# Row sums of the exponentials: an fp32 matmul on TensorE, or a store and a permuted load through DRAM

## The chip, the cores and the metric

The kernel runs on one core of a Trainium2 chip. The metric is the device time of one execution in microseconds (us). TensorE is called PE here, VectorE DVE, ScalarE ACT, GpSimd POOL and SyncE SP; SP issues most of the DMAs. "PEld" is the loading of weights into PE, which overlaps its matmuls.

## The reference

There are 4096 rows (nodes) of 256 features, and a 4096 x 4096 matrix adj. Everything is float32.

```python
agg = adj @ x;  x = layernorm(x + relu(agg @ W.T + b))        # first layer
q, k, v = x @ Wq.T + bq, x @ Wk.T + bk, x @ Wv.T + bv          # second layer
a = q @ k.T / sqrt(256) + adj + adj
x = layernorm(x + softmax(a, axis=-1) @ v)
```

The softmax of a row needs the sum of the 4096 exponentials of that row. The kernel multiplies the unnormalised exponentials with v, and divides by this sum at the end.

## The kernel before, in words

**Stages.** The first stage (0 to about 377 us) computes the first layer. A short middle stage projects its result. The attention stage (about 453 us to the end) goes through 32 tiles of 128 query rows. Only the attention stage has to do with the change.

**One tile t of the attention stage.** The 4096 keys are four chunks c of 1024 columns, eight pieces of 512 columns.

1. PE computes the scores (`score`, three passes of split operands, lines 414 to 416) into four PSUM banks.
2. DVE adds adj and finds the maximum (`add_adj`, line 974); `whole_max` (984 to 991) makes the bias `exp_bias` of the exponential.
3. ACT computes the exponentials in place (`exp`, line 748). Its accumulator writes the sum of each chunk to `row_sum_of[:, slot, c]`: 128 partitions by 4 floats for a tile.
4. SP moves the exponentials of a chunk with four SBUF to SBUF transfers from `scores` to `dealt` (`deal`, line 361). DVE transposes them in 32 x 32 blocks (`transpose_p`, line 998) into `pT`. Dealing and transposing in blocks put the query rows of the attention product in another order than those of the scores.
5. ACT rounds each piece of `pT` to its high part (`pT_hi_part`, line 755). The low part of even pieces is POOL's (line 1248), that of odd pieces DVE's (`pT_lo`, line 835). PE multiplies both with v (`attend`, lines 587 and 592) into `o_bank`.
6. Because the row order differs, the four chunk sums of each row must be moved to the partition in which the row stands in `o_bank`. `move_sums` (line 575) does that with one fp32 matmul of a 128 x 128 permutation matrix, `to_tile`, and the 128 x 4 sums; the trace shows it as two matmuls and two weight loads. The result goes to `t_bank[slot]` in PSUM. `invert_sum` on DVE (lines 1011 and 1013) adds the four and takes the reciprocal. `residual` (1022, 1026) uses it a step later.

**The order of the work.** Every engine runs a list written out by hand, in program order, with semaphores between engines. There are two copies (slots) of `scores`, `row_sum_of`, `inv_sum`, `o_bank` and so on. A step for tile t stands on PE as: scores of tile t+1, chunks 0 and 1; product of tile t-1, pieces 4 to 7; scores of t+1, chunks 2 and 3; `move_sums(t)`; product of tile t, pieces 0 to 3. On DVE a step for tile t is:

```python
pT_lo(t - 1, 2); transpose_p(t - 1, 3); add_adj(*ahead, 0); pT_lo(t - 1, 3)
add_adj(*ahead, 1); transpose_p(t, 0); pT_lo(t, 0); transpose_p(t, 1)
residual(*behind); residual_stats(*behind); pT_lo(t, 1)
add_adj(*ahead, 2); add_adj(*ahead, 3)       # ahead is tile t + 1
whole_max(t + 1, 1 - slot); invert_sum(t, slot); transpose_p(t, 2)
```

SP's list for tile t is `feed`: the deals of its four chunks, and between and behind them loads of z (the queries), of the residual rows, and of adj for the tiles ahead. `adj_ring` holds two chunks of adj, so SP waits (on `s_ready`) until DVE has added a chunk before it loads over it. Its last two entries are `load_adj(t + 2, 0)` and `load_adj(t + 2, 1)`; the second waits for DVE's last `add_adj` of tile t + 1.

The functions in full, with the line numbers of the profile:

Of the kernel before, what the change touches and what calls it, by code (L numbers as in the profile page):

```python
# [32 lines left out]
N, D, P = 4096, 256, 128  # L33
TILES = N // P
# [7 lines left out]
SC = 4  # L42
# [3 lines left out]
QUADS = P // S  # L46
# [14 lines left out]
F32 = mybir.dt.float32  # L61
F32R = mybir.dt.float32r
I32 = mybir.dt.int32
ALU = mybir.AluOpType
# [3 lines left out]

def two_layers(nc, xT, x, adjT, adj, w0T, wq, wk, wvT, b0, bq, bk, bv, eye, to_tile_in, out):
    z_dram = nc.dram_tensor("z_scratch", (TILES, P, 2, HALVES, P), F32, kind="Internal").ap()  # L70
# [52 lines left out]

    to_tile = little("to_tile", [P, P])
    resid = little("resid", [P, 2, D])
# [19 lines left out]
    exp_bias = little("exp_bias", [P, 2, 1])  # L145
    row_sum_of = little("row_sum_of", [P, 2, SC])
    row_sum = little("row_sum", [P, 1])
    inv_sum = little("inv_sum", [P, 2, 1])

    with ExitStack() as ctx:  # L150
# [3 lines left out]
        def sem(name):  # L154
            return ctx.enter_context(nc.semaphore(name))
# [65 lines left out]
        pv_done = sem("pv_done")  # L221
        sum_moved = sem("sum_moved")
        sum_found = sem("sum_found")
# [36 lines left out]
        def _(sp):  # L260
# [20 lines left out]
            sp.dma_start(bk_col[:, :], bk).then_inc(const_loaded, 16)  # L281
            sp.dma_start(to_tile[:, :], to_tile_in).then_inc(const_loaded, 16)
            for slot in range(2):
# [71 lines left out]
            def deal(t, slot, c, quarters=(0, 2, 1, 3)):  # L355
# [4 lines left out]
                for a in quarters:  # L360
                    sp.dma_start(dealt[a * S:(a + 1) * S, c % DR],
                                 scores[:, slot, c * SCW + a * AW:c * SCW + (a + 1) * AW]).then_inc(p_dealt[c], 16)

            def feed(i, slot, again, ahead=2, first=False):

                t = 2 * i + slot
                deal(t, slot, 0)
                if ahead >= 2:
                    sp.wait_ge(s_product, SB * (t + 1))
                    sp.dma_start(z_tile[:, slot].bitcast(F32), z_dram[t + 2]).then_inc(z_loaded[slot], 16)  # L370
                if again:
                    sp.wait_ge(o_read, t - 1)
                    sp.dma_start(resid[:, slot], x1b_dram[t]).then_inc(x1b_loaded[slot], 16)
                deal(t, slot, 1)
                if ahead >= 1:
                    sp.wait_ge(s_ready, SB * (t + 1) + 2)
                    load_adj(t + 1, 2)
                if not first:
                    deal(t, slot, 2)
                if ahead >= 1:  # L380
                    sp.wait_ge(s_ready, SB * (t + 1) + 4)
                    load_adj(t + 1, 3)
                if first:
                    deal(t, slot, 2)
                deal(t, slot, 3)
                if ahead >= 2:
                    for c in range(AR):
                        sp.wait_ge(s_ready, SB * (t + 1) + 2 * c + 6)
                        load_adj(t + 2, c)

            feed(0, 0, False, first=True)
# [9 lines left out]
            deal(TILES - 1, 1, 2)  # L401
            deal(TILES - 1, 1, 3)
            sp.wait_ge(ln_done, 2 * TILES - 1)
            sp.dma_start(out[TILES - 2], normed[:, 0, :]).then_inc(last_stored, 16)
# [6 lines left out]
        def _(pe):  # L411
# [44 lines left out]
            pe.wait_ge(w_loaded, 48)  # L456
            pe.wait_ge(const_loaded, 80)
            for h in range(HALVES):
# [111 lines left out]

            def move_sums(t, slot):

                pe.wait_ge(p_ready, SC * (t + 1))
                need(pe, sum_found, t - 1)
                pe.matmul(t_bank[slot][:, 0:SC], to_tile[:, :], row_sum_of[:, slot, :],
                          start=True, stop=True).then_inc(sum_moved, 1)

            def attend(i, slot, c, chunks=1):
# [22 lines left out]
            def step(i, slot):  # L601

                t = 2 * i + slot
                behind, ahead = (i - 1 + slot, 1 - slot), (i + slot, 1 - slot)
                score(*ahead, 0)
                score(*ahead, 1)
                attend(*behind, 2, chunks=2)
                score(*ahead, 2)
                score(*ahead, 3)
                move_sums(t, slot)  # L610
                attend(i, slot, 0, chunks=2)

            def first_step():

                score(0, 1, 0)
                pe.wait_ge(zv_ready, 4 * (GROUPS - 1) + HALVES)
                project_v(GROUPS // 2 - 1, 1, False, o_bank)
                for c in range(1, SC):
                    score(0, 1, c)
                pe.wait_ge(zv_ready, 4 * GROUPS)  # L620
                attend(0, 0, 0)
                move_sums(0, 0)
                attend(0, 0, 1)

            def last_steps(i):

                score(i, 1, 0)
                score(i, 1, 1)
                attend(i - 1, 1, 2)
                score(i, 1, 2)  # L630
                score(i, 1, 3)
                attend(i - 1, 1, 3)
                attend(i, 0, 0)
                move_sums(2 * i, 0)
                for c in range(1, SC):
                    attend(i, 0, c)
                attend(i, 1, 0)
                move_sums(2 * i + 1, 1)
                for c in range(1, SC):
                    attend(i, 1, c)  # L640
# [10 lines left out]
        def _(act):  # L651
# [105 lines left out]

            def step(t, slot):

                exp(t, slot, 0)  # L760
                for c in range(2 * PP, 3 * PP):
# [16 lines left out]
            with act.Fori(1, TILES // 2 - 1) as i:  # L778
                step(2 * i, 0)
                step(2 * i + 1, 1)  # L780

# [4 lines left out]
            def deal_half(c):  # L786
# [4 lines left out]
                for a in (2, 3):  # L791
                    act.dma_start(dealt[a * S:(a + 1) * S, c % DR],
                                  scores[:, 1, c * SCW + a * AW:c * SCW + (a + 1) * AW]).then_inc(p_dealt[c], 16)

            exp(TILES - 2, 0, 0)
            hi_at_end(TILES - 3, 2)
# [3 lines left out]
            exp(TILES - 2, 0, 3)  # L800
            hi_at_end(TILES - 2, 0)
            exp(TILES - 1, 1, 0)
            deal_half(0)
# [12 lines left out]
        def _(dve):  # L816
# [191 lines left out]

            def invert_sum(t, slot):
                dve.wait_ge(sum_moved, t + 1)  # L1010
                dve.tensor_reduce(row_sum[:, :], t_bank[slot][:, 0:SC], AX_X, ALU.add).then_inc(sum_found, 1)
                dve.wait_ge(sum_found, t + 1)
                dve.reciprocal(inv_sum[:, slot, :], row_sum[:, :]).then_inc(sum_inverted, 1)
# [21 lines left out]
            def step(i, slot):  # L1035
# [16 lines left out]
                whole_max(t + 1, 1 - slot)  # L1052
                invert_sum(t, slot)
                transpose_p(t, 2)
# [17 lines left out]
            def step_before_last(i):  # L1072
# [17 lines left out]
                transpose_p(t, 3, turned_at_end[t, 3], after=2)  # L1090
                invert_sum(t, 0)
                pT_lo(t, 2, turned_at_end[t, 2])

            def last_step(i):
# [18 lines left out]
                lo(2)  # L1113
                invert_sum(t, 1)
                newton_here(t - 1, 0, 0)
# [51 lines left out]
        def _(pool):  # L1167
            pool.wait_ge(const_loaded, 80)

# [170 lines left out]
```

## Times and profile before

| | |
|---|---|
| time, three runs | 1167.34 us median, 1167.19 to 1170.33 |
| profiled execution: its own time | 1168.12 us |
| its span | 1166.4 us |
| granted PE clock, mean | 0.999 |
| PE busy | 1153.8 us, 99% of the span |
| PEld, DVE busy | 1003.7 us (86%), 847.3 us (73%) |
| ACT, POOL busy | 479.7 us (41%), 603.1 us (52%) |
| DMA queue of SP (q1) | 73.7% of the time of 16 DMA engines |

Shares over the whole span hide that the engines work in rounds. In the attention stage one tile takes 22.26 us (two successive `invert_sum` stand at 779.94 and at 802.15 us; the distance varies by a few hundredths). What ends an engine's idle time within a round tells which engine paces it.

### The profile page before, as it was taken

What the parts mean: (1) busy time and instruction counts of PE and PEld (TensorE: products, weight loads), DVE (VectorE), ACT (ScalarE), POOL (GpSimd) and SP (SyncE); (2) the same over time, 40 slices, a digit from 0 to 9 for tenths busy, and PEclk for the clock granted to TensorE, in tenths of its full rate; (3) what the DMA queues carried; (4) which work ended last, traced back from release to release, by engine and by line L of the source; (5) the groups of instructions that cost most, each with busy time, mean ns of one, the idle gap of its engine ahead of it and who ended that gap; (6) DMA issues with size and microseconds to landing.
All of it is one profiled execution on the core that took longest, in us unless ns stands there. A gap on an engine that the chain in (4) does not pass through costs nothing. (4 is left out here: it accounts for less than half of the span.)

```text
span 1166.4 us, 23011 instructions
## 1 busy us (share of the span) xinstructions
PE 1153.8 (99%) x6276; PEld 1003.7 (86%) x6276; DVE 847.3 (73%) x1649; ACT 479.7 (41%) x725; POOL 603.1 (52%) x1072
## 2 busy tenths in 40 slices
PE   9999999999999999999999999999999999999996
PEld 9888888888888898888888888888888888888885
DVE  7665665665656676787887877877877778778786
ACT  6433343343343353353443353344344344334343
POOL 0287777777777740354443453444444444444334
PEclk9999999999999999999999999999999999999999
DMA  8666667667665688999887887788788888788874
GB/s 265 224 214 232 220 218 232 218 223 232 215 235 189 190 249 229 213 217 220 222 217 211 203 224 208 204 219 215 203 213 219 210 210 219 208 208 219 208 197 74
DMA packets 152953, 249.28 MB, mean 214 GB/s; under 512 B 16544, under 2 KB 111520, under 8 KB 152928
## 3 DMA queue, kind: packets, MB, share of 16 engines
q1 hardware_dynamic: 147840, 236.12, 73.7%
q0 software_dynamic: 4512, 12.33, 3.2%
q10 hardware_dynamic: 576, 0.52, 0.3%
q8 instruction: 12, 0.20, 0.1%
q14 instruction: 13, 0.11, 0.0%
HBM read 160.83 MB, written 20.97 MB: 156 GB/s over the span
## 5 line engine op out<-in xcount | busy, mean ns | idle before, releaser
L1248 POOL TENSOR_TENSOR pT_split<-pT,pT_split 128x512 fp32r<-128x512 f32 x125 | 162.3, 1298 | 338.0 <-ACT pT_split L755 337.3
L587 PE MATMUL o_bank<-rhs_split,pT_split 128*128 128x512 f32 x1024 | 247.3, 393 | 0.0
L755 ACT ACTIVATE pT_split<-pT 128x512 fp32r<-128x512 f32 x250 | 144.2, 624 | 249.2 <-DVE pT L998 164.1
L835 DVE TENSOR_TENSOR pT_split<-pT,pT_split 128x512 fp32r<-128x512 f32 x125 | 158.0, 1264 | 113.7 <-ACT pT_split L755 110.9
L477 PE MATMUL o_bank<-rhs_split,a_split 128*128 128x512 f32 x1024 | 238.5, 390 | 0.0
L477 PEld LDWEIGHTS o_bank<-rhs_split,a_split 128*128 128x128 f32 x1024 | 190.1, 188 | 38.1
L587 PEld LDWEIGHTS o_bank<-rhs_split,pT_split 128*128 128x128 f32 x1024 | 189.4, 188 | 38.1 <-ACT pT_split L755 0.4
L685 ACT ACTIVATE a_split<-a_raw 128x1024 fp32r<-128x1024 f32 x128 | 135.3, 1061 | 208.3 <-DMA a_raw<-in_adjT 161.9
L748 ACT ACTIVATE scores<-scores,exp_bias 128x1024 f32<-128x1024 f32 x128 | 146.0, 1142 | 164.1 <-DVE exp_bias L991 164.1
L414 PE MATMUL s_pair<-x1T_split,z_tile 128*128 128x512 f32 x512 | 200.0, 391 | 0.0
L415 PE MATMUL s_pair<-x1T_split,z_tile 128*128 128x512 f32 x512 | 199.9, 390 | 0.0
L416 PE MATMUL s_pair<-x1T_split,z_tile 128*128 128x512 f32 x512 | 199.2, 389 | 0.0
L974 DVE CUSTOM_DVE_ANT_0 scores<-s_pair,adj_ring 128x512 f32<-128x512 f32 x252 | 160.9, 680 | 8.0 <-DMA adj_ring<-in_adj 4.5
L998 DVE STREAM_TRANSPOSE pT<-dealt 128x1024 f32<-128x1024 f32 x125 | 155.3, 1243 | 12.2 <-DVE pT_split L835 2.8
L835 DVE TENSOR_TENSOR a_split<-a_raw,a_split 128x1024 fp32r<-128x1024 f32 x128 | 148.5, 1221 | 1.2 <-ACT a_split L685 1.2
L592 PEld LDWEIGHTS o_bank<-rhs_split,pT_split 128*128 128x128 f32 x1024 | 132.0, 191 | 8.9 <-DVE pT_split L835 1.8
L592 PE MATMUL o_bank<-rhs_split,pT_split 128*128 128x256 f32 x1024 | 134.1, 283 | 2.9 <-DVE pT_split L835 1.6
L482 PEld LDWEIGHTS o_bank<-rhs_split,a_split 128*128 128x128 f32 x1024 | 127.2, 192 | 2.6
L482 PE MATMUL o_bank<-rhs_split,a_split 128*128 128x256 f32 x1024 | 128.0, 283 | 0.0
L416 PEld LDWEIGHTS s_pair<-x1T_split,z_tile 128*128 128x128 f32 x512 | 96.1, 188 | 20.4
L414 PEld LDWEIGHTS s_pair<-x1T_split,z_tile 128*128 128x128 f32 x512 | 96.4, 188 | 18.4
L415 PEld LDWEIGHTS s_pair<-x1T_split,z_tile 128*128 128x128 f32 x512 | 96.4, 188 | 17.7
(113 smaller groups left out, 1080.2 us busy)
## 6 DMA issues: line engine op xcount, KB each, us to landing
a_raw<-in_adjT SPq DMA_DIRECT2D x128, 512.0 KB, 6.0
dealt<-scores SPq DMA_DIRECT2D x508, 128.0 KB, 3.5
adj_ring<-in_adj SPq DMA_DIRECT2D x126, 512.0 KB, 4.7
z_scratch<-z_stage SPq DMA_DIRECT2D x32, 256.0 KB, 3.4
z_tile<-z_scratch SPq DMA_DIRECT2D x32, 256.0 KB, 4.2
x_raw<-in_xT SPq DMA_DIRECT2D x8, 512.0 KB, 4.3
resid<-in_x SPq DMA_DIRECT2D x32, 128.0 KB, 2.2
x_scratch<-normed POOLq DMA_DIRECT2D x32, 128.0 KB, 2.3
```

Source lines behind the costliest of these rows:

```text
L414: pe.matmul(bank, left(HI), right(HI), start=first, stop=False)
L415: pe.matmul(bank, left(HI), right(LO), start=False, stop=False)
L416: return pe.matmul(bank, left(LO), right(HI), start=False, stop=last)
L477: pe.matmul(o_bank[slot][:, :], a_split[:, slot, c, HI, j * P:(j + 1) * P], rhs_split[:, jt, :, :], start=(jt == 0), stop=False)
L482: done = pe.matmul(o_bank[slot][:, D:2 * D], a_split[:, slot, c, LO, j * P:(j + 1) * P], rhs_split[:, jt, HI, :], start=False, stop=(jt == ...
L587: pe.matmul(o_bank[slot][:, :], pT_split[:, piece % 4, HI, k, :], rhs_split[:, piece * GT + k, :, :], start=(piece == 0 and k == 0), stop= ...
L592: done = pe.matmul(o_bank[slot][:, D:2 * D], pT_split[:, piece % 4, LO, k, :], rhs_split[:, piece * GT + k, HI, :], start=False, stop=(pie ...
L748: act.activation(s, s, ACT.Exp, bias=exp_bias[:, slot, :], scale=2.0, accum_out=row_sum_of[:, slot, c:c + 1]).then_inc(p_ready, 1)
L835: return dve.tensor_tensor(out, whole, hi.bitcast(F32), ALU.subtract)
L974: dve.tensor_tensor_reduce(out=scores[:, slot, c * SCW:(c + 1) * SCW] .rearrange("p (a n) -> p a n", a=QUADS)[:, :, b * P:(b + 1) * P], in ...
L998: dve.transpose(turned[:, :, :].rearrange("p w (q i) -> p q w i", q=QUADS), dealt[:, c % DR].rearrange("p q (w i) -> p q w i", i=S)).then_ ...
L1248: pool.tensor_tensor(pT_split[:, PP * c % 4, LO], turned[:, 0:GT], pT_split[:, PP * c % 4, HI].bitcast(F32), ALU.subtract).then_inc(pT_lo_ ...
```

## The change

The matmul `move_sums` goes, with the matrix `to_tile` and its load. Instead SP stores `row_sum_of` of the tile to a scratch tensor in DRAM right behind the last deal (`store_sums`), and later loads it back with the query rows permuted on the DRAM side (`load_sums`), into a new SBUF tile `sums_moved`. `load_sums` waits for the store to have landed; it stands behind the two loads of adj at the end of `feed`. `invert_sum` now waits for this load and reads `sums_moved` in SBUF, not PSUM; its place in DVE's list stays. ACT waits, ahead of the exponentials of a tile, for the store of the tile two before it.

```diff
@@ SP
+            def store_sums(t, slot):
+                sp.dma_start(sums_dram[t], row_sum_of[:, slot]).then_inc(sum_stored[slot], 16)
+            def load_sums(i, slot):
+                sp.wait_ge(sum_stored[slot], 16 * (i + 1))
+                need(sp, sum_found, 2 * i + slot - 1)
+                sp.dma_start(sums_moved[:, slot], sums_dram[2 * i + slot].rearrange("(s a) c -> a s c", a=QUADS)
+                             ).then_inc(sum_loaded[slot], 16)
@@ SP, feed
                 deal(t, slot, 3)
+                store_sums(t, slot)
                 if ahead >= 2:
                     for c in range(AR):
                         sp.wait_ge(s_ready, SB * (t + 1) + 2 * c + 6)
                         load_adj(t + 2, c)
+                load_sums(i, slot)
@@ PE
-            def move_sums(t, slot):
-                pe.wait_ge(p_ready, SC * (t + 1))
-                need(pe, sum_found, t - 1)
-                pe.matmul(t_bank[slot][:, 0:SC], to_tile[:, :], row_sum_of[:, slot, :],
-                          start=True, stop=True).then_inc(sum_moved, 1)
...
                 score(*ahead, 3)
-                move_sums(t, slot)
                 attend(i, slot, 0, chunks=2)
@@ ACT
-            def step(t, slot):
+            def step(t, slot, stored=0):
+                need(act, sum_stored[slot], 16 * stored)
                 exp(t, slot, 0)
@@ DVE
-            def invert_sum(t, slot):
-                dve.wait_ge(sum_moved, t + 1)
-                dve.tensor_reduce(row_sum[:, :], t_bank[slot][:, 0:SC], AX_X, ALU.add).then_inc(sum_found, 1)
+            def invert_sum(i, slot):
+                t = 2 * i + slot
+                dve.wait_ge(sum_loaded[slot], 16 * (i + 1))
+                dve.tensor_reduce(row_sum[:, :], sums_moved[:, slot, :], AX_X, ALU.add).then_inc(sum_found, 1)
```

In the last two tiles the same pair stands behind the last deal of each tile (tile 31: `store_sums(TILES - 1, 1)` and at once `load_sums`), with no load of adj between.

SP's queue at the end of a step, in the loop over the tiles, stood so before (`dealt` is chunk 3 of tile t, `adj_ring` are chunks 0 and 1 of adj for tile t + 2):

```order
L361 DMA dealt<-scores 32x4x256 [waits p_ready]
L361 DMA dealt<-scores 32x4x256 x3
L388 REGISTER_ALU
L325 ISA [waits s_ready]
L325 DMA adj_ring<-in_adj 128x1024
```

And now, to the loop's branch (`sums_scratch` is the DRAM tensor):

```order
L362 DMA dealt<-scores 32x4x256 [waits p_ready]
L362 DMA dealt<-scores 32x4x256 x3
L366 ISA
L366 DMA sums_scratch<-row_sum_of 128x4
L400 REGISTER_ALU
L326 ISA [waits s_ready]
L326 DMA adj_ring<-in_adj 128x1024
L400 REGISTER_ALU
...
L326 DMA adj_ring<-in_adj 128x1024
L372 DMA sums_moved<-sums_scratch 128x1x4 [waits sum_found,sum_stored1]
L406 REGISTER_ALU
```

The store came in between the last deal and the first load of adj, and the load of the sums behind the second load of adj, with a wait for the store.

DVE's list at the end of the same step, before:

```order
L988 SCALAR_TENSOR_TENSOR row_max<-chunk_max,c_all 128x1
L991 TENSOR_TENSOR exp_bias<-c_all,row_max 128x1 [waits max_shifted]
L1011 TENSOR_REDUCE row_sum<-t_bank 128x1 [waits sum_moved]
L1013 RECIPROCAL inv_sum<-row_sum 128x1 [waits sum_found]
L249 REGISTER_ALU
L998 STREAM_TRANSPOSE pT<-dealt 128x4x8x32 [waits p_dealt2,pT_lo_dve,pT_lo_pool]
```

And now:

```order
L995 SCALAR_TENSOR_TENSOR row_max<-chunk_max,c_all 128x1
L998 TENSOR_TENSOR exp_bias<-c_all,row_max 128x1 [waits max_shifted]
L1019 TENSOR_REDUCE row_sum<-sums_moved 128x1 [waits sum_loaded1]
L1021 RECIPROCAL inv_sum<-row_sum 128x1 [waits sum_found]
L251 REGISTER_ALU
L1005 STREAM_TRANSPOSE pT<-dealt 128x4x8x32 [waits p_dealt2,pT_lo_dve,pT_lo_pool]
```

Nothing moved on DVE; what the reduction waits for is another semaphore, and behind it stands the transpose of chunk 2.

## Rows read from the trace of the kernel before

**Rows 1.** The page: busy time of each engine.
```profile
PE 1153.8 (99%) x6276; PEld 1003.7 (86%) x6276; DVE 847.3 (73%) x1649; ACT 479.7 (41%) x725; POOL 603.1 (52%) x1072
```
**Rows 2.** Stretches: us, busy PE, PEld, DVE, ACT, POOL, clock, DMA share, GB/s.
```profile
690.00:890.00 200.00, 200.00 (x1026) 171.35 (x1026) 156.60 (x325) 83.30 (x144) 89.96 (x162) 1.00 0.81 212
1112.00:1166.00 54.00, 44.40 (x241) 37.99 (x239) 39.75 (x89) 20.59 (x36) 21.85 (x34) 0.98 0.59 132
```
**Rows 3.** Timeline of PE around move_sums: start, us, engine, line, what, count.
```profile
776.59 0.39 PE L416 MATMUL s_pair<-x1T_split,z_tile 128*128 128x512 f32 x1
776.82 0.28 PE L575 MATMUL t_bank<-row_sum_of,to_tile 128*128 128x4 f32 x2
776.95 2.31 PE L587 MATMUL o_bank<-rhs_split,pT_split 128*128 128x512 f32 x9
```
**Rows 4.** Groups of PE: move_sums, both passes of 32 tiles.
```profile
L575 PE MATMUL t_bank<-row_sum_of,to_tile 128*128 128x4 f32 x64 | 8.9, 210 | 0.0
```
**Rows 5.** Timeline of DVE, one round; brackets: idle before, what ended it.
```profile
779.94 0.16 DVE L1011 TENSOR_REDUCE row_sum<-t_bank 128x1 f32<-128x4 f32 x1
780.33 1.25 DVE L998 STREAM_TRANSPOSE pT<-dealt 128x1024 f32<-128x1024 f32 x1
782.87 1.37 DVE L835 TENSOR_TENSOR pT_split<-pT,pT_split 128x512 fp32r<-128x512 f32 x1 [1.29 <-ACT pT_split L755]
...
789.75 1.23 DVE L998 STREAM_TRANSPOSE pT<-dealt 128x1024 f32<-128x1024 f32 x1
793.55 1.37 DVE L835 TENSOR_TENSOR pT_split<-pT,pT_split 128x512 fp32r<-128x512 f32 x1 [2.57 <-ACT pT_split L755]
...
802.15 0.16 DVE L1011 TENSOR_REDUCE row_sum<-t_bank 128x1 f32<-128x4 f32 x1
```
**Rows 6.** Timeline of ACT: the high parts of pieces 6, 7 and of 0, 1.
```profile
785.70 1.16 ACT L755 ACTIVATE pT_split<-pT 128x512 fp32r<-128x512 f32 x2 [1.72 <-DVE pT L998]
...
792.37 1.15 ACT L755 ACTIVATE pT_split<-pT 128x512 fp32r<-128x512 f32 x2 [3.25 <-PE o_bank L592]
```
**Rows 7.** Waits of DVE from 490 to 1112 us: us in total, times, longest.
```profile
DVE pT_split L835 <- ACT pT_split L755: 103.7, 56, 2.6
```
**Rows 8.** Timeline of PE: the product of tile t-1, pieces 4 to 7.
```profile
788.07 3.79 PE L587 MATMUL o_bank<-rhs_split,pT_split 128*128 128x512 f32 x16
```
**Rows 9.** Timeline of SP from 774 to 785 us: start and time of the issues.
```profile
774.23 2.48 SPq L361 DMA_DIRECT2D dealt<-scores  x4
778.28 1.55 SPq L325 DMA_DIRECT2D adj_ring<-in_adj  x2
781.81 2.50 SPq L361 DMA_DIRECT2D dealt<-scores  x4
```
**Rows 10.** DMA issues: engine, count, KB each, median us from issue to landing.
```profile
dealt<-scores SPq DMA_DIRECT2D x508, 128.0 KB, 3.5
adj_ring<-in_adj SPq DMA_DIRECT2D x126, 512.0 KB, 4.7
...
resid<-x_bv_scratch SPq DMA_DIRECT2D x32, 128.0 KB, 4.3
out<-normed POOLq DMA_DIRECT2D x30, 128.0 KB, 4.2
...
out<-normed SPq DMA_DIRECT2D x2, 128.0 KB, 1.7
```
**Rows 11.** The second adj load of the pair alone (issue at 779.5 us).
```profile
DMA to landing us min/median/max: 6.2/6.2/6.2
```
**Rows 12.** The deal behind it alone (issue at 781.8 us).
```profile
DMA to landing us min/median/max: 3.1/3.1/3.1
```
**Rows 13.** Timeline of DVE near the end: tile 30's sum, then tile 31's.
```profile
1138.92 0.12 DVE L1011 TENSOR_REDUCE row_sum<-t_bank 128x1 f32<-128x4 f32 x1
...
1154.72 0.15 DVE L1011 TENSOR_REDUCE row_sum<-t_bank 128x1 f32<-128x4 f32 x1
```
**Rows 14.** Timeline of SP near the end: the last deals.
```profile
1143.12 5.61 SPq L361 DMA_DIRECT2D dealt<-scores  x8
```

More of the change, by code:

```diff
@@ L66, with two_layers @@
 AX_X = mybir.AxisListType.X
-def two_layers(nc, xT, x, adjT, adj, w0T, wq, wk, wvT, b0, bq, bk, bv, eye, to_tile_in, out):
+def two_layers(nc, xT, x, adjT, adj, w0T, wq, wk, wvT, b0, bq, bk, bv, eye, out):
+    sums_dram = nc.dram_tensor("sums_scratch", (TILES, P, SC), F32, kind="Internal").ap()
     z_dram = nc.dram_tensor("z_scratch", (TILES, P, 2, HALVES, P), F32, kind="Internal").ap()
@@ L122, in little @@
         return t
-    to_tile = little("to_tile", [P, P])
     resid = little("resid", [P, 2, D])
@@ L146, in two_layers @@
     row_sum_of = little("row_sum_of", [P, 2, SC])
+    sums_moved = little("sums_moved", [P, 2, SC])
     row_sum = little("row_sum", [P, 1])
@@ L221, in two_layers @@
         pv_done = sem("pv_done")
-        sum_moved = sem("sum_moved")
+        sum_stored = [sem(f"sum_stored{i}") for i in range(2)]
+        sum_loaded = [sem(f"sum_loaded{i}") for i in range(2)]
         sum_found = sem("sum_found")
@@ L281, in _ @@
             sp.dma_start(bk_col[:, :], bk).then_inc(const_loaded, 16)
-            sp.dma_start(to_tile[:, :], to_tile_in).then_inc(const_loaded, 16)
             for slot in range(2):
@@ L402, in _ @@
             deal(TILES - 1, 1, 3)
+            store_sums(TILES - 1, 1)
+            load_sums(TILES // 2 - 1, 1)
             sp.wait_ge(ln_done, 2 * TILES - 1)
@@ L456, in _ @@
             pe.wait_ge(w_loaded, 48)
-            pe.wait_ge(const_loaded, 80)
+            pe.wait_ge(const_loaded, 64)
             for h in range(HALVES):
@@ L621, in first_step @@
                 attend(0, 0, 0)
-                move_sums(0, 0)
                 attend(0, 0, 1)
@@ L633, in last_steps @@
                 attend(i, 0, 0)
-                move_sums(2 * i, 0)
                 for c in range(1, SC):
@@ L637, in last_steps @@
                 attend(i, 1, 0)
-                move_sums(2 * i + 1, 1)
                 for c in range(1, SC):
@@ L778, in _ @@
             with act.Fori(1, TILES // 2 - 1) as i:
-                step(2 * i, 0)
-                step(2 * i + 1, 1)
+                step(2 * i, 0, i)
+                step(2 * i + 1, 1, i)
             def hi_at_end(t, c):
@@ L793, in deal_half @@
                                   scores[:, 1, c * SCW + a * AW:c * SCW + (a + 1) * AW]).then_inc(p_dealt[c], 16)
+            act.wait_ge(sum_stored[0], 16 * (TILES // 2 - 1))
             exp(TILES - 2, 0, 0)
@@ L801, in _ @@
             hi_at_end(TILES - 2, 0)
+            act.wait_ge(sum_stored[1], 16 * (TILES // 2 - 1))
             exp(TILES - 1, 1, 0)
@@ L1052, in step @@
                 whole_max(t + 1, 1 - slot)
-                invert_sum(t, slot)
+                invert_sum(i, slot)
                 transpose_p(t, 2)
@@ L1090, in step_before_last @@
                 transpose_p(t, 3, turned_at_end[t, 3], after=2)
-                invert_sum(t, 0)
+                invert_sum(i, 0)
                 pT_lo(t, 2, turned_at_end[t, 2])
@@ L1113, in last_step @@
                 lo(2)
-                invert_sum(t, 1)
+                invert_sum(i, 1)
                 newton_here(t - 1, 0, 0)
@@ L1167, in _ @@
         def _(pool):
-            pool.wait_ge(const_loaded, 80)
+            pool.wait_ge(const_loaded, 64)
             def newton(n, slot):
@@ L1309, in column @@
         return np.ascontiguousarray(np.asarray(b).reshape(HALVES, P).T)
-    to_tile = score_order(np.tile(np.eye(P, dtype=np.float32), (TILES, 1)))[:P].copy()
     arrays = {
@@ L1328 @@
         "eye": np.eye(P, dtype=np.float32),
-        "to_tile": to_tile,
     }
```

## The prediction, made before the changed kernel was run

> **What bounds the kernel now.** I read the page first. PE is busy 99% of the span, all others well below [rows 1]. Busy shares are averages, so next came the stretches: from 690 to 890 us PE is busy 200.0 of 200.0 us at full clock, DVE 156.6 [rows 2]. The reader should see that PE paces the attention stage, and that DVE has 43 of 200 us free, nearly 5 us in a round of about 22.3.
>
> The timelines then tell how much of that free time is real slack. Two successive sums on DVE stand 22.21 us apart [rows 5]; over the stage it is 22.26. Within a round DVE is idle twice before a low part: 1.29 us and 2.57 us, both ended by ACT's high part [rows 5]. The first wait is a latency in DVE's own chain: its transpose of chunk 2 ends near 781.6, ACT takes 1.15 us for two pieces, DVE goes on. It would follow DVE wherever DVE goes. The second is longer because ACT itself waited until 792.37, ended by PE's product [rows 6], though the transpose that began at 789.75 was over by 790.98, and ACT starts about 0.1 after a transpose. So only about 792.37 - 791.07 = 1.3 us of the second wait is slack that a late DVE can use up; 1.27 is again latency. The 28 rounds from 490 to 1112 us have 56 such waits of 103.7 us [rows 7], 3.70 a round; less 2 x 1.28 leaves 1.14, so 1.3 is fair to within 0.2. A DVE round without PE's brake takes 22.26 - 1.3 = 20.96 us.
>
> **What the change takes away.** PE loses `move_sums`: two passes a tile, 210 ns each, 8.9 us busy in all [rows 4]. But passes overlap, so busy time overstates. A matmul ahead of the sum starts at 776.59, the sum at 776.82, the next product at 776.95 [rows 3]: the sum moves PE's starts on by 0.13 us. 32 x 0.13 = 4.2 us, if PE goes on pacing. The load of `to_tile` goes from the start, where it is behind others; I cost that at nothing. DVE's reduction of 128x4 from SBUF instead of PSUM: 0.16 us either way, nothing.
>
> **What it adds on SP.** Two issues a tile. Issues of adj take about 0.36 us. After the deals of chunk 3, SP is free from 776.71 to 778.28 [rows 9], so the store's issue is hidden. After the second adj load SP is free from 779.83 to 781.81 [rows 9], so the load's issue is hidden as well. ACT's new wait is for a store some 40 us old: nothing.
>
> **What it adds on DVE.** This decides. Today DVE reaches the sum at 779.94 with the result long there (PE had it at 777). Now the sum must be in DRAM and back:
>
> - store issued at about 776.8, behind the deals;
> - load issued at the earliest behind the second adj load, at 779.95, and after the store has landed;
> - DVE free for it at 779.94, that is, before the load is even issued. The second adj load is released by DVE's last `add_adj` (its issue begins at 779.83 - 0.36 = 779.47), so however late DVE is, the load is late with it. The wait W is therefore paid anew in each round and can't be run ahead of.
>
> Neither transfer is in the trace. Their bounds: the fastest landing is 1.7 us, a store on a quiet queue at the end [rows 10]. In the loop a deal takes 3.5 in the median, a store of rows by POOL 4.2, a load of residual rows (issued right behind a larger load, as this one is) 4.3, adj 4.7 [rows 10], and the adj load just ahead of the sums 6.2 [rows 11]. Yet the deal issued 2.3 us behind that one takes 3.1 and lands at 784.9, ahead of 785.7 [rows 12]. The sums are 2 KB, so bytes cost nothing; queueing and latency do. I take 3.1 for the store (lands 779.9, just in time) and 4.2 for the load, near the residual row: 779.95 + 4.2 = 784.15, W = 4.2 us. Lowest W 1.7, highest 779.95 + 6.2 with a store that lands 0.5 late: 6.7.
>
> The Trainium skill puts the shortest DMA round trip to HBM at about 800 ns ("DMA: Bandwidth & Descriptors", section "Latency and other measured facts"). By that page W could be 0.8, under the slack, and the time that of the hidden case below. The trace has no landing under 1.7 [rows 10].
>
> **What waits behind DVE.** The transpose of chunk 2 is next in DVE's list, behind it the low parts, the transpose of chunk 3, the adds; behind those ACT's high parts, and PE's product. PE starts pieces 4 to 7 at 788.07, four matmuls a piece and 3.79 us for sixteen [rows 8], so piece 6 is wanted at about 789.9; ACT had it begun at 785.70 with 1.16 us for two, done by 786.9 [rows 6]. DVE's lead is 3.0 us. It is used up once: the wait of tile 0 (no slack, about 3 to 4 us) does that. From then on each round takes the DVE chain: 20.96 + W = 25.16 us, which is 2.9 us more than 22.26. PE then waits about 2.9 us a round, and its saved 0.13 is worth nothing there.
>
> **The sum.** Tiles 1 to 29: 29 x (4.2 - 1.3) = +84.1 us. Tile 0: its wait against the lead, 0. PE's sums outside those rounds, 3 x 0.13 = -0.4. The end: tile 30's sum is wanted at 1138.92, tile 31's at 1154.72 [rows 13]; the last deals are out at 1148.73 [rows 14], so store and load, at 1.7 to 4.2 each, land between 1152.2 and 1157.1: 0 to 2.4 late, tile 30 similar. I take +1. Together +84.7. The profiled execution took 1168.12 us, so 1252.8; the runs' median is 0.8 lower: 1252 us.
>
> **Rivals.**
>
> (a) Fast landings. Quiet rows hold for 2 KB as well: W of 1.7 to 2.4, middle 2.05. 29 x 0.75 = +22, about 1189. For it: nothing but 16 bytes a partition moves. Against it: the one quiet row is from the end; the DMA engines are busy 0.81 of the time in the stage [rows 2], and 1 MB of adj was issued in the 1.7 us before.
>
> (b) The other side: the trip is hidden and PE's matmul is gained. It needs W at or under 1.3 in every round; then PE paces and the time is 1167.3 - 4.2 = 1163.1 us. For it: the wait on PE is real slack. Against it: the load isn't issued until DVE is there, and 1.3 is below the fastest landing. It decides at W = 1.3.
>
> (c) Strict order. The sums land after the adj ahead of them: 785.7 at the earliest, W of 5.7 to 6.7, middle 6.2. 29 x 4.9 = +142, about 1310; at 5.7 it is 1295. For it: [rows 11]. Against it: the deal that overtook [rows 12]. The Trainium skill says that descriptors are taken in ring order on each DMA engine and that a semaphore's increment lands after every earlier write of that engine (same page, "Queues, rings and completion order"). By that rule the sum is this rival's. The trace agrees only in part, since 784.9 is before 785.7.
>
> (d) The clock. In the last 54 us PE has gaps and the clock is 0.98 [rows 2]. A fall by 2% in a PE that waits 2.9 us in 25 would lie inside the wait; no price.
>
> **Chances.** Forecast (W between 2.5 and 5.4) 0.76; (a) 0.09; (b) 0.03; (c) 0.12. The forecast's own range: 29 x 1.2 = +35, to 29 x 4.1 = +119, 1202 to 1287. I widen to 1190 and 1295, which leaves out (b), part of (a) and most of (c). A difference under 0.3% is about what can't be told from no change here. (b) is -0.36%, a hair outside: faster 0.03, same 0.02, slower 0.95.
>
> **What would show it.** In the changed profile, DVE's reduction of `sums_moved` has idle time of about 4.2 us before it, 30 times, some 125 us, ended by the DMA of the sums; successive sums stand 25.2 us apart; PE is idle some 85 us, before the products of pieces 4 to 7, ended by ACT; ACT's waits on PE's product [rows 6] are nearly gone, those on the transpose longer. The landing of `sums_moved` in the DMA list reads 4.2. I am wrong if rounds are not W + 21.0 us: then DVE's idle time held other slack than the 1.3; wrong in size only if the landing differs; wrong altogether if PE still has no gaps.

## The result: 9.6% slower, and the profile after

The changed kernel took 1278.61 us in the median of four runs (1278.29 to 1283.05), against 1167.26 before: a ratio of 1.0959, 95% interval 1.0945 to 1.0972. The forecast was 1252 us with a range from 1190 to 1295. The time lies in the range; the growth of 111.4 us is 27 us more than the 84.7 forecast. On another chip the same kernel took 1273.26 us (ratio 1.0898, 1.0862 to 1.0935), so some 5 us belong to the chip or to the start of a run. The experiments ran on three chips, on which the kernel before took 1167.77 us (experiments 1 to 4), 1167.62 (the second run of the changed kernel, 5, 7 and 8) and 1167.73 (6 and 9). Each ratio is to the kernel before on the same chip. The profiled execution of the changed kernel took 1283.05 us, the slowest of its four.

From the page of the changed kernel, engines and their share of the span, and the granted clock in 40 slices (beside [rows 1]):

```profile
PE 1189.1 (93%) x6212; PEld 1015.0 (79%) x6212; DVE 851.3 (66%) x1649; ACT 479.8 (37%) x725; POOL 604.7 (47%) x1072
...
PE   8999999999999998999898889998999889998986
...
PEclk9899999999999999999999998999999998999898
```

PE has lost its 99%, and no other engine has taken its place: every share fell. No engine's work fills the round any more, so waits must set it. The waits of DVE and of PE name them (us in total, times, longest):

```profile
DVE row_sum L1019 <- DMA sums_moved<-sums_scratch: 128.4, 31, 5.5
...
DVE pT_split L842 <- ACT pT_split L759: 78.8, 62, 1.3
...
DVE scores L981 <- DMA adj_ring<-in_adj: 14.5, 23, 1.0
```

```profile
PE o_bank L595 <- ACT pT_split L759: 78.1, 49, 3.9
```

DVE waits 128.4 us for the load of the sums, 4.1 us each time. PE waits 78.1 us for ACT's high parts; in the loop before it has no such wait. The chain between the two stands in the timelines of one round. DVE (start, us, line, what; in brackets the idle time before and what ended it), beside [rows 5]:

```profile
851.92 1.36 DVE L842 TENSOR_TENSOR pT_split<-pT,pT_split 128x512 fp32r<-128x512 f32 x1 [1.30 <-ACT pT_split L759]
...
859.10 0.69 DVE L981 CUSTOM_DVE_ANT_0 scores<-s_pair,adj_ring 128x512 f32<-128x512 f32 x1 [0.40 <-DMA adj_ring<-in_adj]
...
860.93 0.16 DVE L998 TENSOR_TENSOR exp_bias<-c_all,row_max 128x1 f32<-128x1 f32 x1
865.47 0.16 DVE L1019 TENSOR_REDUCE row_sum<-sums_moved 128x1 f32<-128x4 f32 x1 [4.38 <-DMA sums_moved<-sums_scratch]
865.66 0.16 DVE L1021 RECIPROCAL inv_sum<-row_sum 128x1 f32<-128x1 f32 x1
865.86 1.25 DVE L1005 STREAM_TRANSPOSE pT<-dealt 128x1024 f32<-128x1024 f32 x1
868.41 1.37 DVE L842 TENSOR_TENSOR pT_split<-pT,pT_split 128x512 fp32r<-128x512 f32 x1 [1.30 <-ACT pT_split L759]
```

SP in the same round, beside [rows 9]: the store, two loads of adj, the load of the sums:

```profile
857.55 0.46 SPq L366 DMA_DIRECT2D sums_scratch<-row_sum_of  x1
858.86 2.05 SPq L326 DMA_DIRECT2D adj_ring<-in_adj  x2
861.22 0.66 SPq L372 DMA_DIRECT2D sums_moved<-sums_scratch  x1
```

ACT and PE at the end of the chain:

```profile
871.33 1.15 ACT L759 ACTIVATE pT_split<-pT 128x512 fp32r<-128x512 f32 x2 [1.82 <-DVE pT L1005]
```

```profile
872.02 2.11 PE L595 MATMUL o_bank<-rhs_split,pT_split 128*128 128x512 f32 x8 [2.00 <-ACT pT_split L759]
```

DVE is free at about 861.1, the load is issued at 861.22 and the sum starts at 865.47, 4.25 us after the issue; DVE stood waiting, so that is when the load had landed. The load waits for the store: this was issued at 857.55 and took 3.7 us. Over the sums of tiles 1 to 29 the load was issued 0.53 us after DVE was free, and the sum followed 3.74 us after the issue (2.7 to 4.7), on average. The transpose of chunk 2 stands behind the sum in DVE's list, then the low part, then the transpose of chunk 3, and only this gives ACT pieces 6 and 7, for which PE stops until 872.02. The second wait for ACT that was 2.57 us before [rows 5] is now 1.30: the slack is used up.

From tile 1 to tile 29 the sums stood 22.14 us apart on average before (493.88 to 1113.80 us, 28 rounds) and stand 25.89 apart now (503.20 to 1228.20). 28 x 3.753 = 105.1 us of the 114.9 by which the profiled executions differ. Another 9.3 us had come up by the sum of tile 1, and 0.6 behind that of tile 29.

### The profile page after: what moved, and what is told of

Read it like the earlier page. It is cut to its first block and busy times, and to the rows that moved or that the text cites. A ratio compares the mean times of both kernels' runs of the same rounds, so it can differ in the third digit from the quotient of the medians.

```text
span 1281.4 us, 23046 instructions
## 1 busy us (share of the span) xinstructions
PE 1189.1 (93%) x6212; PEld 1015.0 (79%) x6212; DVE 851.3 (66%) x1649; ACT 479.8 (37%) x725; POOL 604.7 (47%) x1072
## 5 line engine op out<-in xcount | busy, mean ns | idle before, releaser
L595 PE MATMUL o_bank<-rhs_split,pT_split 128*128 128x512 f32 x1024 | 270.7, 413 | 78.1 <-ACT pT_split L759 78.1
L595 PEld LDWEIGHTS o_bank<-rhs_split,pT_split 128*128 128x128 f32 x1024 | 195.7, 196 | 139.3 <-ACT pT_split L759 100.0
L689 ACT ACTIVATE a_split<-a_raw 128x1024 fp32r<-128x1024 f32 x128 | 135.3, 1061 | 212.2 <-DMA a_raw<-in_adjT 200.2
L600 PEld LDWEIGHTS o_bank<-rhs_split,pT_split 128*128 128x128 f32 x1024 | 144.6, 208 | 10.1 <-DVE pT_split L842 2.1
L600 PE MATMUL o_bank<-rhs_split,pT_split 128*128 128x256 f32 x1024 | 144.7, 297 | 2.1 <-DVE pT_split L842 1.9
```

The costliest lines, as they stand in the source:

```text
L595: pe.matmul(o_bank[slot][:, :], pT_split[:, piece % 4, HI, k, :], rhs_split[:, piece * GT + k, :, :], start=(piece == 0 and k == 0), stop= ...
L600: done = pe.matmul(o_bank[slot][:, D:2 * D], pT_split[:, piece % 4, LO, k, :], rhs_split[:, piece * GT + k, HI, :], start=False, stop=(pie ...
```

## The experiments

Two numbers are read from each run's trace: W, DVE's mean wait ahead of the reduction, and R, the mean round between the sums of tiles 1 and 29 (W over the sums of tiles 2 to 29).

| run | median us | W | R | R - W |
|---|---|---|---|---|
| before | 1167.3 | 0 | 22.14 | |
| changed | 1278.6 | 4.25 | 25.89 | 21.64 |
| changed, second run | 1273.3 | 4.05 | 25.72 | 21.67 |
| matmul and trip | 1272.4 | 4.08 | 25.70 | 21.62 |
| two loads | 1335.3 | 6.05 | 27.65 | 21.60 |
| permuted store | 1285.7 | 4.49 | 26.09 | 21.60 |
| early store | 1260.0 | 3.57 | 25.29 | 21.72 |
| load ahead of adj | 1216.7 | 2.05 | 23.69 | 21.64 |
| early trip | 1162.5 | 0.05 | 21.92 | |
| late sum | 1163.0 | 0 | 22.13 | |
| no matmul, no trip | 1161.8 | 0 | 21.92 | |
| early trip and late sum | 1161.0 | 0 | 22.06 | |

In the two kernels with the late sum, R is taken at a place some 14 us further on and so holds less of the shorter rounds at the start. From tile 8 to 28 a round is 22.26 us before, 22.06 with the late sum and with no matmul and no trip, 21.97 with the early trip and 21.99 with both.

**The theory** is that of the prediction: DVE stands in line for the trip through DRAM, and its round is its own work plus that wait. Its main rival: the two small transfers themselves hold up SP's queue and the DMA engines, so that deals and adj come late whoever waits for the sums.

**1. The sum taken later.** Only DVE's list is changed:

```diff
                 transpose_p(t, 1)
+                invert_sum(*behind)
                 residual(*behind)
...
                 whole_max(t + 1, 1 - slot)
-                invert_sum(i, slot)
                 transpose_p(t, 2)
```

(Likewise in the first and the last steps.)

> The changed kernel with the reduction and reciprocal of tile t moved in DVE's list from behind whole_max to just ahead of the residual of tile t in the next step, some 15 us later; store and load stay where they are. Theory (DVE waits in line for the trip through DRAM, and all behind it waits too): the load has long landed, DVE waits for nothing, PE paces again and has 32 matmuls less, so 1167.3 - 4.2 = 1163 us, between 1162 and 1166. Rival (the two small transfers themselves, in SP's queue and on the DMA engines, delay deals and adj): still well above, 1180 us or more.

Measured 1162.96 us (1161.26 to 1164.3), ratio to before 0.9957 (0.9945 to 0.9970). Every DMA of the changed kernel is still made, at the same place in SP's list, and the whole loss is gone. Its timeline of DVE:

```profile
769.54 1.25 DVE L1005 STREAM_TRANSPOSE pT<-dealt 128x1024 f32<-128x1024 f32 x1
770.71 0.12 DVE L1019 TENSOR_REDUCE row_sum<-sums_moved 128x1 f32<-128x4 f32 x1
771.31 0.48 DVE L1030 SCALAR_TENSOR_TENSOR acc<-o_bank,inv_sum,resid 128x256 f32<-128x256 f32 x1 [0.29 <-DVE inv_sum L1021]
...
777.29 0.16 DVE L998 TENSOR_TENSOR exp_bias<-c_all,row_max 128x1 f32<-128x1 f32 x1
777.49 1.25 DVE L1005 STREAM_TRANSPOSE pT<-dealt 128x1024 f32<-128x1024 f32 x1
```

The reduction follows the transpose with no idle time, and the transpose of chunk 2 follows `exp_bias` at once. The wait of 0.29 us for the reciprocal is new, since the residual now comes right behind it. The stall came of where DVE waits, not of the transfers as such: the rival falls.

**2. Neither matmul nor trip.** The kernel before without `move_sums`. It leaves out the permutation, so rows are divided by other rows' sums:

```diff
-                dve.wait_ge(sum_moved, t + 1)
-                dve.tensor_reduce(row_sum[:, :], t_bank[slot][:, 0:SC], AX_X, ALU.add)
+                dve.wait_ge(p_ready, SC * (t + 1))
+                dve.tensor_reduce(row_sum[:, :], row_sum_of[:, slot, :], AX_X, ALU.add)
...
-                move_sums(t, slot)
```

> The kernel before without the matmul, and with DVE reducing row_sum_of as it is, in the wrong row order: no matmul, no trip. It leaves out the permutation of the sums. What the matmul costs PE by the starts of its neighbours is 0.13 us, so 32 x 0.13 = 4.2 us less than before: 1163 us. By PE's busy time (8.9 us) it would be 1158. If it is hidden, 1167. Against the late sum it shows what the two transfers cost when nobody waits: theory 0 to 1 us.

Measured 1161.82 us (1159.45 to 1168.94), ratio 0.9952 (0.9939 to 0.9964). The matmul is worth 5.9 us, between 4.2 and 7.1 by the interval: the 4.2 read from the starts of its neighbours is at the lower end, the 8.9 of busy time outside. When nobody waits for them, the two transfers cost 1.1 us by the medians (1162.96 against 1161.82), which the spread of either kernel doesn't tell from nothing.

**3. The matmul put back beside the trip.**

```diff
                 score(*ahead, 3)
+                move_sums(t, slot)
                 attend(i, slot, 0, chunks=2)
...
                 dve.wait_ge(sum_loaded[slot], 16 * (i + 1))
-                dve.tensor_reduce(row_sum[:, :], sums_moved[:, slot, :], AX_X, ALU.add)
+                dve.wait_ge(sum_moved, t + 1)
+                dve.tensor_reduce(row_sum[:, :], t_bank[slot][:, 0:SC], AX_X, ALU.add)
```

> The changed kernel with the matmul put back on PE at its old place; DVE still waits for the load of the sums, then reduces the matmul's result. Theory: PE isn't the bound in the attention stage, so the matmul is free here, and the time is that of the changed kernel, 1278.6 us, within 1.5. Rival (PE's work still counts because its gaps come late in the chain): 4 us more, 1283.

Measured 1272.38 us, ratio 1.0898 (1.0882 to 1.0914). That was 6 us under the changed kernel as first timed, and under both expectations; so the changed kernel was run again:

> The changed kernel once more, unaltered, as a base on this chip for the runs beside it (the kernel with matmul and trip took 1272.4 us where the changed one had taken 1278.6 on another chip). If that difference was the chip's: 1272 us. If the matmul on PE really shortens the wait: 1278 us again.

Measured 1273.26 us (1272.88 to 1273.56). Between the two kernels lie 0.9 us, each with the same ratio of 1.0898 to the kernel before beside it. They ran on different chips, and the intervals of the two ratios alone would allow some 5 us either way. The rounds are sharper: 25.70 us with the matmul, 25.72 without, which is 0.6 us in 28. The matmul's 5.9 us are worth nothing once DVE's wait sets the round. PE's idle time in the two profiles, ahead of the same product, with the matmul and without:

```profile
PE o_bank L605 <- ACT pT_split L773: 74.0, 49, 4.6
```

```profile
PE o_bank L595 <- ACT pT_split L759: 77.8, 48, 4.6
```

PE waits 3.8 us longer in all where the matmul is gone: what it freed has turned into waiting.

**4. The load made twice** (the edit is abridged: `...` stands for the same source as before).

```diff
+                for k in range(2):
+                    if k:
+                        sp.wait_ge(sum_loaded[slot], 32 * i + 16)
                     sp.dma_start(sums_moved[:, slot], ...).then_inc(sum_loaded[slot], 16)
...
-                dve.wait_ge(sum_loaded[slot], 16 * (i + 1))
+                dve.wait_ge(sum_loaded[slot], 32 * (i + 1))
```

> The changed kernel with the load of the sums made twice in a row, the second waiting for the first, DVE waiting for both. Theory (a DVE round is its own work plus the wait, one for one): the second landing, on a quieter queue, takes 2.2 to 3.5 us, the wait of DVE grows by that from 4.2 to 6.4 to 7.7 us, and 29 rounds give +64 to +102: 1343 to 1380 us. Rival (part of the wait is swallowed elsewhere): much less than the growth of the wait times 29.

Measured 1335.31 us (two runs, 1334.71 and 1335.91), 8 us under the expected range: the second landing was quicker than expected, W grew by 2.0 us and not by 2.2 to 3.5. One for one held: against experiment 3, on the same chip, W rose from 4.08 to 6.05 and R from 25.70 to 27.65.

**5. The load ahead of adj.** The store stays where it was:

```diff
                 store_sums(t, slot)
+                load_sums(i, slot)
                 if ahead >= 2:
                     for c in range(AR):
                         sp.wait_ge(s_ready, SB * (t + 1) + 2 * c + 6)
                         load_adj(t + 2, c)
-                load_sums(i, slot)
```

> The changed kernel with the load of the sums issued ahead of the two adj loads at the end of feed; the store stays behind the last deal. The load now waits for the store's landing alone (issue 857.6 + 4.0 = 861.6 in the profile's round, 0.6 after DVE is ready). Theory Q (what makes the load's landing long, 4.2 us after its issue against 1.8 for a second one behind it, is the megabyte of adj ahead of it on the queue): landing about 2, wait 2.6, round 21.6 + 2.6 = 24.2, which is 1.6 less, so 29 x 1.6 = 47 less: 1225 to 1235 us. Rival (the load is slow by its 128 pieces of 16 bytes): wait 4.5 or more, 1280 us or above.

Measured 1216.68 us (1216.01 to 1220.62), ratio 1.0422 (1.0383 to 1.0462): 56.6 us less than the changed kernel beside it, and 8 us under the expected range, as W fell to 2.05, not 2.6. Its SP and DVE:

```profile
779.10 0.64 SPq L372 DMA_DIRECT2D sums_moved<-sums_scratch  x1
780.00 0.91 SPq L326 DMA_DIRECT2D adj_ring<-in_adj  x2
```

```profile
779.31 0.16 DVE L998 TENSOR_TENSOR exp_bias<-c_all,row_max 128x1 f32<-128x1 f32 x1
781.16 0.16 DVE L1019 TENSOR_REDUCE row_sum<-sums_moved 128x1 f32<-128x4 f32 x1 [1.69 <-DMA sums_moved<-sums_scratch]
```

The same load, with the two adj loads behind it and not ahead, is used 2.06 us after its issue. Over the sums of tiles 1 to 29 that is 2.09 us (2.04 to 2.27), against 3.67 (2.8 to 4.5) in the changed kernel beside it. So 1.6 of the load's 3.7 us came of the megabyte of adj issued just ahead, and 2.1 are there without it. Here SP waits for the store before it loads adj, yet adj is not late for it: DVE's wait for adj did not grow (12.5 us from 530 to 1120 us in 25 rounds, 13.1 in 23 rounds of the changed kernel).

**6. The store earlier.** Load where it was:

```diff
+                sp.wait_ge(p_ready, SC * (t + 1))
+                store_sums(t, slot)
                 deal(t, slot, 3)
-                store_sums(t, slot)
```

> The changed kernel with the store issued ahead of the last deal of the tile, the load where it was, behind both adj loads. It tells what of the wait is the store's. Theory Q (the load's landing is long by the adj ahead of it): the load's issue comes at most 0.3 us earlier (it stood 0.5 behind the second adj load's issue), wait 3.8 us instead of 4.05, 29 x 0.25 = 7 less: 1263 to 1271 us. Rival (the two legs of the trip share the wait evenly): wait about 2, some 1215 us as with the load ahead of adj.

Measured 1259.95 us (1259.73 to 1261.28), ratio 1.0794 (1.0777 to 1.0810). 13.3 us less than the changed kernel, or 12 by the ratios, as the two ran on different chips. W is down by 0.48 where 0.25 was expected: just outside, but far from an even share. The load is now issued 0.02 us after DVE is free, against 0.41 in the second run of the changed kernel: the store's landing had held it up. The sum follows 3.55 us after the issue, so the greater part of W lies there.

**7. The trip earlier.** Store as in 6, and the load behind the last deal and ahead of adj:

```diff
+                sp.wait_ge(p_ready, SC * (t + 1))
+                store_sums(t, slot)
                 deal(t, slot, 3)
-                store_sums(t, slot)
+                load_sums(i, slot)
                 if ahead >= 2:
...
-                load_sums(i, slot)
```

> The changed kernel with the store issued ahead of the last deal, as soon as the exponentials are there, and the load right behind that deal, ahead of the adj loads; DVE's list as it is. The store goes 2.7 us earlier (854.8), lands near 858.8, the load is issued then and lands near 861 to 862: wait 0 to 1 us. Rounds of 21.6 + wait against PE's 22.13: PE paces again or nearly. Theory: 1163 to 1175 us. Rival (the trip jams the queue so that adj comes late, whoever waits for the sums): 1200 us or more.

Measured 1162.47 us (1160.62 to 1166.08), ratio 0.9960 (0.9944 to 0.9976). DVE's list is that of the changed kernel, the transfers are the same, and the loss is gone. SP and DVE of its trace:

```profile
768.25 0.37 SPq L366 DMA_DIRECT2D sums_scratch<-row_sum_of  x1
769.97 2.49 SPq L362 DMA_DIRECT2D dealt<-scores  x4
772.80 0.64 SPq L372 DMA_DIRECT2D sums_moved<-sums_scratch  x1
774.02 1.54 SPq L326 DMA_DIRECT2D adj_ring<-in_adj  x2
```

```profile
775.59 0.16 DVE L999 TENSOR_TENSOR exp_bias<-c_all,row_max 128x1 f32<-128x1 f32 x1
775.70 0.16 DVE L1020 TENSOR_REDUCE row_sum<-sums_moved 128x1 f32<-128x4 f32 x1
```

Store and load are hidden behind the deals, and the sum is there when DVE comes. PE is busy 200.00 of 200 us again:

```profile
690.00:890.00 200.00, 200.00 (x1019) 171.20 (x1018) 158.02 (x325) 84.78 (x147) 91.40 (x163) 1.00 0.85 216
```

**8. The permutation in the store.**

```diff
-                sp.dma_start(sums_dram[t], row_sum_of[:, slot])
+                sp.dma_start(sums_dram[t].rearrange("(a s) c -> s a c", a=QUADS), row_sum_of[:, slot])
...
-                sp.dma_start(sums_moved[:, slot], sums_dram[2 * i + slot].rearrange("(s a) c -> a s c", a=QUADS)
+                sp.dma_start(sums_moved[:, slot], sums_dram[2 * i + slot]
```

> The changed kernel with the permutation moved from the load to the store: the load now reads 128 rows in order and can be spread over all DMA engines, the store writes them permuted. Theory Q (queue behind adj): the load still lands 4.2 us after its issue, no difference, within 5 us of the changed kernel beside it. Rival S (the permuted load, whose slowest dimension is 4, is confined to few engines and slow by that): the load lands 1 us or more sooner, 29 us or more less.

Measured 1285.68 us (1283.38 to 1289.77), ratio 1.1012 (1.0968 to 1.1056). Both expectations were wrong: it is 12.4 us slower. W is 4.49 against 4.05, and 0.44 x 28 = 12.3. The load in plain row order is issued in less time but lands later:

```profile
782.52 0.33 SPq L372 DMA_DIRECT2D sums_moved<-sums_scratch  x1
```

DVE took that sum at 786.74, 4.22 us after the issue; in the changed kernel beside it one round had the issue at 777.14, of 0.65 us, and the sum at 780.71, 3.57 after. Over the sums of tiles 1 to 29 it is 4.11 us against 3.67, and that difference is all of the rise in W. That the permutation made the load slow is refuted; why the plain one is slower stays open. The Trainium skill says that a copy runs on as many DMA engines, up to 16, as divide the slowest dimensions of both sides ("DMA: Bandwidth & Descriptors", section "Why a DMA increments its semaphore by 16 and not by 1"). By that the permuted load, whose slowest dimension is 4, would use 4 engines and the plain one 16. The packet counts of the pages agree. They stand here for the changed kernel, for the one with two loads and for this one:

```profile
DMA packets 161641, 249.34 MB, mean 196 GB/s; under 512 B 25360, under 2 KB 120208, under 8 KB 161616
...
DMA packets 165865, 249.41 MB, mean 187 GB/s; under 512 B 29584, under 2 KB 124432, under 8 KB 165840
...
DMA packets 162025, 249.35 MB, mean 194 GB/s; under 512 B 25744, under 2 KB 120592, under 8 KB 162000
```

A second permuted load in each of 32 tiles adds 4224 packets, 132 each: 128 pieces and 4 more. A plain load in place of the permuted one adds 384, 12 each: it has 16 more than its pieces where the other has 4, if the store kept its own count. The plain one would then have to wait for the most loaded of 16 engines behind the same adj. That would fit the sign, but no trace shows when each engine was done, so this last step is only argued.

**9. Early trip and late sum together.**

> Early trip (store ahead of the last deal, load behind it and ahead of adj) and late sum (reduction just ahead of the residual) together. Theory: with the early trip alone DVE waits 0.05 us a round and PE paces; nothing is left to gain, 1162 to 1163.5 us, as either alone (1162.5 and 1163.0). Rival (each hides only part of a wait): 1160 us or less.

Measured 1161.01 us (1159.99 to 1162.34), ratio 0.9943 (0.9930 to 0.9957). It lies between the two expectations, 1.5 to 2 us under either alone, with ranges that overlap. By the median it is the fastest kernel that computes the whole result: 6.7 us faster than the one before, by its run beside it. It is also not to be told from the kernel with neither matmul nor trip (1161.82), so no cost of moving the sums is left that these runs could show.

## Why the prediction was right, and where it was off

The mechanism was forecast: DVE waits in each round for the trip, and PE behind it. The time lies in the range because the wait, the largest term, was right in size, in part by luck, and because the range is wide. Several smaller terms were off, and together they made the forecast 27 us too low.

- **The bound and its change of hands: right.** PE paced before, DVE with its wait after. Experiments 1 and 7 take away the wait alone, in two ways, and the loss goes.
- **W of 4.2 us, a wait at each sum: right.** Predicted 30 waits of some 125 us in all; the trace has 31 of 128.4. But the fit to 0.1 us is luck, for two errors cancel. The store landed in 4.0 us in the median, not 3.1, and so held the load's issue up by some 0.5 us; the load then took 3.7 us, not 4.2. Experiment 6 shows the first of them apart.
- **DVE's round without PE's brake, 20.96 us: off by 0.7.** This is the largest term in what the forecast lacks. R - W is 21.60 to 21.72 in seven runs with W from 2.05 to 6.05. Two parts of the gap are seen. The slack was 1.1 us, not 1.3: DVE's waits for ACT fell from 3.70 a round [rows 7] to 2.60 (72.8 us in 28 rounds). And DVE now waits for adj, 13.9 us in these 28 rounds, 0.50 each, against 3.9 us and 0.14 before. From the mean round before (next point) that gives 22.14 - 1.10 + 0.36 = 21.40; the last 0.24 is in no wait that was singled out. The timeline above shows one wait for adj, 0.40 us at 859.10: the adj chunk is loaded behind the deal of chunk 2, this waits for the transpose of chunk 0, and that is late with DVE. The prediction listed who waits behind DVE and left out this loop through SP back to DVE. The loop is read from the timelines; no run takes it away. The whole gap was seven-tenths of a microsecond a round, and times 28 some 19 us.
- **The round of 22.26 us: too long for a mean.** From tile 1 to 29 it was 22.14, as the first four rounds were shorter (21.2 to 21.7). 28 x 0.12 = 3 us more of growth.
- **DVE's lead of 3 us: the step failed.** The forecast had tile 0's wait swallowed by it, which leaves 2.9 us of lag at the sum of tile 1. DVE was 9.3 us late there (503.20 against 493.88). Of that 4.0 us arose ahead of tile 0's wait, where both kernels are the same. The other 5.3 are what was left of two waits of 4.22 and 4.70 us, so 3.6 us of them were swallowed and not 5.5. A lead that is used up would also show at the end, as a shorter stretch behind tile 29's sum; that was 0.6 us longer. Why the first stage started the attention 4 us later stays open: ACT's wait for adj's transpose was 161.9 us before and 200.2 in the changed kernel's profile, but it was 184.9 in experiment 3, whose tile 0 came 0.2 us late without its wait. In the second run of the changed kernel tile 1's sum was 3.9 us late.
- **The end: +1 forecast, +0.6 measured** (from the sum of tile 29 to the end of the span, 52.6 us before, 53.2 after). The last sum waited 0.44 us.
- **The account.** The profiled executions differ by 114.9 us where 84.7 were forecast. The 30 us more are 19 of DVE's own round, 3 of the round before, 1 of W and 6 of the lag at tile 1.
- **PE's gaps: some 85 us forecast, 78.1 measured,** ended by ACT. PE was also busy for 35 us more, at a lower clock (below).
- **PE's matmul, 4.2 us if it counts: somewhat low.** 5.9 (4.2 to 7.1), and worth nothing in the changed kernel, as forecast.
- **The rivals.** (a) and (b) needed W of 2.4 or less; neither came to pass in the changed kernel. Experiment 5 has the W of (a), 2.05, but because the load stands ahead of adj; its time is 1217 and not 1189, as DVE's own round is 21.64. Experiment 7 is (b), at 1162.5 where 1163.1 was priced. The load was never used under 2.0 us after its issue, so nothing came near the W of 0.8 that the prediction mentions. (c), strict order behind adj, gave W of at least 5.7; measured 4.25 on average. In the round shown the second adj load was issued at 860.6 and took 5.7 us, so it landed at 866.3, while the sums issued behind it were read at 865.47. The ring-order rule of the Trainium skill ("DMA: Bandwidth & Descriptors", "Queues, rings and completion order") speaks of each DMA engine by itself; the trace shows that for whole transfers a later one can complete first. So the rival had carried over to whole transfers what holds for one engine. Experiment 5 shows the weaker form: what stands ahead costs 1.6 us on average, not all of its landing.
- **(d), the clock.** It fell more than the 0.98 taken, and was worth nothing all the same (below).

## What to carry to other kernels

Before work is moved off the engine that paces, find out in whose list the new wait will stand and what is queued behind it there: a 0.2 us matmul on PE was replaced with a 4 us wait on DVE, an engine with a mere 1.1 us of slack in a round, though it was idle for 22% of the stage. Slack is what is left of the idle time once the latencies of the engine's own chain are taken off. A trip through DRAM is as good as free if it is issued early and waited for late; where the trip is moved forward by a few microseconds (the store ahead of the last deal, the load ahead of adj) or the use is put some 14 us further on, the same change is a gain of 0.4 to 0.6%. Moving only one leg was not enough here: the load ahead of adj left 4.2% of loss, the store ahead of the last deal 7.9%.

## What the runs showed of the hardware

- A load of 2 KB in 128 pieces was used 2.04 to 2.27 us after its issue where the two adj loads stood behind it, and 2.7 to 4.7 us after, 3.7 on average, with these two 512 KB loads just ahead on SP's queue. The second of two such loads in a row added 2.0 us.
- A 2 KB store of the same sums, issued behind four deals of 128 KB, landed after 4.0 us in the median (2.8 to 5.5).
- The load's issue on SP took 0.65 us in permuted row order, 0.33 in plain order.
- The granted clock of PE went down with PE's idle time, from 1.00 in the loop before to 0.96 and 0.93. A mean between full (1.00, 2.4 GHz) and the lower level (0.50, 1.2 GHz) means that part of the time was at the lower one. In the changed kernel PE was idle from 841 to 842 us and nearly so from 844 to 846, and from 848 to 850, in the product behind these gaps, the clock was 0.50 (the same columns as below):

```profile
841.00:842.00 1.00, 0.00 (x1) 0.00 (x1) 0.21 (x1) 0.68 (x2) 0.00 (x0) 1.00 0.00 0
844.00:846.00 2.00, 0.12 (x1) 0.00 (x0) 2.00 (x4) 0.68 (x2) 1.26 (x2) 1.00 1.01 164
...
848.00:850.00 2.00, 2.00 (x10) 1.91 (x9) 2.00 (x6) 0.74 (x2) 0.00 (x0) 0.50 1.16 216
```

Stretches of the changed kernel and of the one with two loads (us; busy PE, PEld, DVE, ACT, POOL; clock; DMA share; GB/s):

```profile
530.00:1215.00 685.00, 614.60 (x2947) 509.79 (x2947) 465.96 (x950) 247.43 (x428) 266.39 (x473) 0.96 0.82 182
```

```profile
690.00:890.00 200.00, 175.25 (x808) 143.13 (x807) 124.68 (x255) 65.42 (x114) 70.14 (x126) 0.93 0.74 169
```

PE's busy time rose by 35 us against before though two matmuls a tile were gone. The clock accounts for it: a mean of 0.973 over 1281.4 us is an estimated 69 us at half speed, which adds 35 us to the same work. The time did not follow: R - W is 21.6 to 21.7 whatever the mean clock (0.95 to 0.99 in these seven runs), since PE was not what the round waited for. A matmul row that grows in a kernel that got slower need not be the cause.
